# One stage by groups of five tiles between the relational and the last pass of a graph network

**Trace summary.** One profiled execution on the slowest core, in us unless ns is written; L12 is line 12 of the kernel. 1 busy time (PEld: TensorE's weight loads), 2 busy tenths in 40 slices (PEclk: granted clock), 3 DMA queues, 4 the chain that ended last, 5 costly groups with the idle time before them and its releaser, 6 DMA issues. The chain is left out here.

```text
span 6097.8 us, 108003 instructions
## 1 busy us (share of the span) xinstructions
PE 4407.6 (72%) x22268; PEld 3531.9 (58%) x22269; DVE 3446.1 (57%) x9237; ACT 1756.7 (29%) x5329; POOL 3093.7 (51%) x3449
## 2 busy tenths in 40 slices
PE   5888875777777777777778455566957778477876
PEld 3566654666656666666667344564846566255654
DVE  7777764555555555555555556555245557544445
ACT  0444431111122222222222100002245556255554
POOL 0455545555455554555455565545655551055553
PEclk9999988999988888888889677777967778666666
DMA  1333337444334333153331565531453333133333
GB/s 45 106 109 110 110 91 159 122 108 111 84 99 143 98 105 102 56 164 93 102 108 32 178 212 175 171 111 60 147 151 80 80 81 95 57 81 78 80 78 75
DMA packets 648659, 647.56 MB, mean 106 GB/s; under 512 B 312822, under 2 KB 554676, under 8 KB 648532
## 3 DMA queue, kind: packets, MB, share of 16 engines
q0 software_dynamic: 145968, 374.55, 21.8%
q1 hardware_dynamic: 404580, 217.37, 13.3%
q10 hardware_dynamic: 97984, 54.35, 3.0%
HBM read 468.24 MB, written 176.82 MB: 106 GB/s over the span
## 5 line engine op out<-in xcount | busy, mean ns | idle before, releaser
L930 POOL DMA_INDIRECT G<-h_dram,idx x1572 | 1505.4, 958 | 1232.8 <-DVE prodm L1187 434.8
L1105 PE MATMUL ps_a<-hotm,msg 128*128 128x128 f32 x4716 | 837.3, 312 | 326.7 <-DVE arena L1194 192.9
L1105 PEld LDWEIGHTS ps_a<-hotm,msg 128*128 128x128 f32 x4716 | 784.4, 220 | 488.0 <-issue 205.8
L1093 PE MATMUL ps_e<-nnw,attT 128*128 128x256 f32 x2358 | 835.8, 442 | 241.8 <-ACT attT L1126 112.8
L1194 DVE TENSOR_TENSOR arena<-ps_a,arena 128x256 f32 x1404 | 589.8, 420 | 569.3 <-PE ps_a L1105 239.5
L930 POOL DMA_INDIRECT G<-feat_dram,idx x420 | 398.3, 948 | 566.7 <-POOLq L242 239.0
L1140 ACT ACTIVATE msg<-prodm 128x256 f32<-128x256 f32 x786 | 327.3, 417 | 1068.3 <-DVE prodm L1187 499.1
L742 POOL DMA_INDIRECT rec_dram<-rec,pos x392 | 377.6, 963 | 507.5 <-ACT rec L613 410.5
L1093 PEld LDWEIGHTS ps_e<-nnw,attT 128*128 128x128 f32 x2358 | 415.2, 220 | 303.4 <-ACT attT L1126 129.2
L1372 PE MATMUL ps_a<-arena 128*128 128x128 f32 x1572 | 320.5, 369 | 284.6 <-issue 169.3
L1671 POOL DMA_INDIRECT arena<-rel_dram,idx x393 | 375.2, 955 | 277.7 <-DVE msg L1845 184.2
(11 more groups left out here) (344 smaller groups left out, 7977.5 us busy)
## 6 DMA issues: line engine op xcount, KB each, us to landing
gate<-rec_dram SPq DMA_DIRECT2D x126, 384.0 KB
G<-msg_dram SPq DMA_DIRECT2D x300, 128.0 KB
msg_dram<-msg ACTq DMA_DIRECT2D x270, 128.0 KB
rel_dram<-stage SPq DMA_DIRECT2D x25, 1040.0 KB
G<-h_dram,idx POOLq DMA_INDIRECT x1572
aT<-edge_attr SPq DMA_DIRECT2D x98, 128.0 KB
msg_dram<-arena ACTq DMA_DIRECT2D x90, 128.0 KB
attT<-attT_dram SPq DMA_DIRECT2D x74, 144.0 KB
```

The source lines that it names most:

```text
L930: pool.indirect_dma_start(G[:, n % width, :], None, table, bass.IndirectOffsetOnAxis(ap=idx[:, which, n:n + 1], axis=0)).then_inc(sem(f"sw ...
L1093: t.matmul(ps_e[s % BANKS][:], attT[:, s // HU, s % HU, :], nnw[:], start=True, stop=True).then_inc(sem("ew"), 1)
L1105: last = t.matmul(ps_a[s % BANKS][:, h, :], of[:, h * P:(h + 1) * P], hot[:, s, :], start=True, stop=True)
```

**Old kernel.**

| what | value |
|---|---|
| median of 3 runs | 6114.06 us (6106.98 to 6127.68) |
| profiled execution: time, span | 6099.62 us, 6097.8 us |
| mean granted TensorE clock | 0.817 of full speed |
| PE, DVE, ACT, POOL busy, share of the span | 72%, 57%, 29%, 51% |
| last accumulation of the relational pass | at 5206.4 us |
| softmax's sum and factors (DVE, ACT, PE) | 5214.8 to 5221.2 us |
| ScalarE `hs` activation of a tile; copy to `cur` | 0.61 us; 0.33 us (5 in 1.63 us) |
| statistics to variance; root to `nmr`, all tiles | 1.2 us; 1.4 us (5250.1 to 5251.5) |
| `arena` zeroed in the weights' block | 5.47 us |
| weights' products, sums and `ew` (DVE) | 5284.3 to 5290.8 us |
| last pass: GpSimd's first gather; DVE's first score | 5321.8 us; 5337.9 us |

**Reference program.**

```python
h = jnp.maximum(_layernorm(x, axis=-1), 0.0)
x = x + _L2_gnn_ref(h, L2_gnn_W, L2_gnn_a_src, L2_gnn_a_dst, edge_index, edge_type_8)
h = jnp.maximum(_layernorm(x, axis=-1), 0.0)
x = x + _L3_gnn_ref(h, edge_index, edge_weight, L3_gnn_Ws, L3_gnn_bs, L3_gnn_aw, L3_gnn_ab)

# L2: one softmax over all edges, then a sum into the receiving nodes
attn = jax.nn.softmax(jax.nn.leaky_relu(attn_src + attn_dst, negative_slope=0.2), axis=0)
out = jax.ops.segment_sum((h_src * attn[:, :, None]).reshape(-1, OUT_DIM), dst, num_segments=num_nodes)

# L3: features of every node, a score of every edge, a weighted mean at the source nodes
feats = jnp.einsum('nd,hdo->hno', x, Ws) + bs[:, None, :]
a_s = jnp.einsum('hno,ho->hn', feats, aw_src)
a_d = jnp.einsum('hno,ho->hn', feats, aw_dst)
score = a_s[:, src] + a_d[:, dst] + aw_e[:, None] * elem[None, :] + ab[:, None]
w = jnp.exp(-jax.nn.relu(score / 20.0))
out = seg(w * feats[:, dst]) / seg(w)
```

**Patch.** The scaling and adding leave the block after the relational pass, which now hands over only `factor`; `normalize()` is no longer called here, and the features' block goes. One unrolled block does all by groups of TG = 5 tiles: VectorE scales, adds, takes statistics and variance; ScalarE takes the root, writes `hs` and copies both PSUM results; TensorE transposes, multiplies, and adds the bias with a matmul of one row of ones. `hs` is not stored to DRAM, and `hT` is not written. The L3 weights are loaded by the sync engine during the relational pass, and VectorE forms their products in the block after it. The sum of the last pass is zeroed at the start of that pass.

```diff
+        def group_variance(v, step, g, stats, mean, var, t0):
+            at = slice(g * TG, (g + 1) * TG)
+            m0, m1, s0, s1 = (stats[:, at, k] for k in (1, 4, 2, 5))
+            v.tensor_tensor(mean[:, at], m0, m1, ALU.add)
...
+        def group_root(g, var, rstd):
+            nc.scalar.activation(rstd[:, at], var[:, at], ACT.Sqrt).then_inc(sem("root"), 1)
+        def normalized(u, hs, rstd, nmr):
+            nc.scalar.activation(hs[:, u % TG:u % TG + 1, :], X[:, u:u + 1, :], ACT.Relu, bias=nmr[:, u:u + 1],
+                                 scale=rstd[:, u:u + 1]).then_inc(sem("h"), 1)
+        def turn_rows(u, hs, ps_t):
+            s, to = u % TG, ps_t[u % len(ps_t)]
+            nc.tensor.transpose(to[:, 0, :], hs[:, s, 0:P], ident[:])
+            nc.tensor.transpose(to[:, 1, :], hs[:, s, P:D], ident[:]).then_inc(sem("turned"), 1)
...
 # relational pass, sync engine, after the stores to kept_d; VectorE sets W3's constant columns
+                            for h in range(DH):
+                                sp.dma_start(W3[:, h, 0:D1]..., L3_gnn_Ws[...]).then_inc(sem("w_in"), 16)
...
 # block after the relational pass, VectorE
                             v.tensor_tensor(rise, rise, most[:, 0:1, :]..., ALU.subtract).then_inc(sem("lowered"), 1)
+                            for m in range(2):
+                                for j in range(DH + 1):
+                                    v.tensor_tensor(scratch[:, m, j, :]..., W3[:, j, 0:D1]..., aw[:, m, :]..., ALU.mult)
...
+                            for m in range(2):
+                                dot = v.tensor_reduce(W3[:, :, D1 + m * NH:D1 + (m + 1) * NH], scratch[:, m, :, :]..., AX.X, ALU.add)
+                            step(dot)
+                            v.tensor_tensor(W3[:, DH, D1 + NH:WC3], W3[:, DH, D1 + NH:WC3], ab[:], ALU.add)
...
-                            step(v.tensor_tensor(tiles_at, tiles_at, most[:, 2:3, :].to_broadcast([P, T, NH]), ALU.mult))
-                            parts = accr.rearrange("p t (h d) -> p (t h) d", h=NH)
-                            step(v.tensor_tensor(parts, parts, tiles_at..., ALU.mult))
-                            step(v.tensor_tensor(X[:], X[:], accr, ALU.add))
+                            v.tensor_tensor(factor[:], tiles_at, most[:, 2:3, :].to_broadcast([P, T, NH]), ALU.mult)
...
 # the new block; HELD = 10 buffers of stage, 2 of ps_t, 4 of ps_f; CUR, FEAT, STAGE = 1, 2, 3
+                        def _(dve):
+                            for g in range(T // TG):
+                                at = slice(g * TG, (g + 1) * TG)
+                                step(v.tensor_tensor(parts, parts, factor[:, at, :]..., ALU.mult))
+                                step(v.tensor_tensor(X[:, at, :], X[:, at, :], accr[:, at, :], ALU.add))
+                                if g > 0:
+                                    scale(g - 1)
+                                for t in range(g * TG, (g + 1) * TG):
+                                    v.bn_stats(stats[:, t:t + 1, :], X[:, t:t + 1, :]).then_inc(sem("stats"), 1)
+                                dve.wait_ge(sem("stats"), (g + 1) * TG)
+                                group_variance(v, step, g, stats, mean, var, t0)
+                                if g > 1:
+                                    taken(g - 2)
+                            v.tensor_copy(idx[:, 1, 0:NC2], meta2[:, :, 1])
+                            scale(T // TG - 1)
+                            v.tensor_tensor(ew[:], ..., ALU.mult)
+                            taken(T // TG - 2)
+                            taken(T // TG - 1)
+                        def _(act):
+                            for t in range(T + STAGE):
+                                g, s = divmod(t, TG)
+                                if t == 0 or s == TG - 2 and t < T - TG:
+                                    g = 0 if t == 0 else g + 1
+                                    act.wait_ge(sem("var"), g + 1)
+                                    group_root(g, var, rstd)
+                                if t < T:
+                                    act.wait_ge(sem("norm"), t // TG + 1)
+                                    if t >= TG:
+                                        act.wait_ge(sem("turned"), t - TG + 1)
+                                    normalized(t, hs, rstd, nmr)
+                                u = t - CUR
+                                if 0 <= u < T:
+                                    act.wait_ge(sem("turned"), u + 1)
+                                    if u >= TG:
+                                        act.wait_ge(sem("rows"), u - TG + 1)
+                                    nc.scalar.copy(cur[:, u % TG, :], ps_t[u % 2][:]...).then_inc(sem("cur"), 1)
+                                u = t - STAGE
+                                if 0 <= u < T:
+                                    act.wait_ge(sem("rows"), u + 1)
+                                    if u >= HELD:
+                                        act.wait_ge(sem(f"feat_out{u % HELD}"), u // HELD * 16)
+                                        act.wait_ge(sem("as"), u // TG - 1)
+                                    nc.scalar.copy(stage[:, u % HELD, :], ps_f[u % 4][:]).then_inc(sem("staged"), 1)
+                        def _(pe):
+                            for t in range(T + FEAT):
+                                if t < T:
+                                    pe.wait_ge(sem("h"), t + 1)
+                                    if t >= 2:
+                                        pe.wait_ge(sem("cur"), t - 1)
+                                    turn_rows(t, hs, ps_t)
+                                u = t - FEAT
+                                if u >= 0:
+                                    if u >= 4:
+                                        pe.wait_ge(sem("staged"), u - 3)
+                                    nc.tensor.matmul(ps_f[u % 4][:], ones[0:1, 0:P], W3[0:1, DH, :], start=True, stop=False)
+                                    pe.wait_ge(sem("cur"), u + 1)
+                                    for h in range(DH):
+                                        last = nc.tensor.matmul(ps_f[u % 4][:], cur[:, u % TG, h * P:(h + 1) * P], W3[:, h, :],
+                                                                start=False, stop=(h == DH - 1))
+                                    last.then_inc(sem("rows"), 1)
...
 # last pass, VectorE
+                            v.memset(acc3, 0.0).then_inc(sem("zeroed"), 1)
+                            dve.wait_ge(sem("zeroed"), 1)
...
-        relational_attention()
-        normalize()
-        distance_attention()
+        with ExitStack() as ctx:
+            W3 = sb(ctx, "W3", [P, DH + 1, WC3])
...
+            relational_attention(W3, aw, awe, ab, factor)
+            distance_attention(W3, awe, factor)
```

More of the change, by code:

```diff
@@ L901, in normalize, with group_scale @@
                 clear_semaphores()
+        def group_variance(v, step, g, stats, mean, var, t0):
+            at = slice(g * TG, (g + 1) * TG)
+            m0, m1, s0, s1 = (stats[:, at, k] for k in (1, 4, 2, 5))
+            v.tensor_tensor(mean[:, at], m0, m1, ALU.add)
+            v.tensor_tensor(t0[:, at], m0, m1, ALU.subtract)
+            step(v.tensor_tensor(var[:, at], s0, s1, ALU.add))
+            v.tensor_scalar(mean[:, at], mean[:, at], 0.5, None, ALU.mult)
+            step(v.tensor_tensor(t0[:, at], t0[:, at], t0[:, at], ALU.mult))
+            step(v.tensor_scalar(t0[:, at], t0[:, at], 0.25, EPS, ALU.mult, ALU.add))
+            v.scalar_tensor_tensor(var[:, at], var[:, at], 1.0 / D, t0[:, at], ALU.mult, ALU.add).then_inc(sem("var"), 1)
+        def group_scale(v, step, g, mean, var, rstd, nmr, t0):
+            at = slice(g * TG, (g + 1) * TG)
+            step(v.reciprocal(rstd[:, at], rstd[:, at]))
+            step(v.tensor_tensor(t0[:, at], rstd[:, at], rstd[:, at], ALU.mult))
+            step(v.tensor_tensor(t0[:, at], t0[:, at], var[:, at], ALU.mult))
+            step(v.tensor_scalar(t0[:, at], t0[:, at], -0.5, 1.5, ALU.mult, ALU.add))
+            step(v.tensor_tensor(rstd[:, at], rstd[:, at], t0[:, at], ALU.mult))
+            v.scalar_tensor_tensor(nmr[:, at], mean[:, at], -1.0, rstd[:, at], ALU.mult, ALU.mult).then_inc(sem("norm"), 1)
+        def group_root(g, var, rstd):
+            at = slice(g * TG, (g + 1) * TG)
+            nc.scalar.activation(rstd[:, at], var[:, at], ACT.Sqrt).then_inc(sem("root"), 1)
[6 more added lines that the diff above has]
+            nc.tensor.transpose(to[:, 1, :], hs[:, s, P:D], ident[:]).then_inc(sem("turned"), 1)
         def one_hot_distance(act, chunk, column, dist):
@@ L1472, in gated, with relational_attention @@
                     clear_semaphores()
-        def relational_attention():
+        H1 = HD + 1
+        D1 = NH * H1
+        FC = D1 + NH
+        WC3 = D1 + 2 * NH
+        def relational_attention(W3, aw, awe, ab, factor):
             WC = D + 2 * NH
@@ L1680, in _ @@
```

(107 more changed lines are left out.)

**Effect.** The edit hardly moved the run time (+0.22%).

The changed kernel takes 6133.46 us (median of 28 runs), the kernel before 6118.49 us (median of 29). The ratio is 1.0022, with a 95% interval of 1.0015 to 1.0030: slower by some 13.5 us, where 30 us less were forecast. One run of each kernel was disturbed and is left out of the ratio.

A forecast was written before the change was run, and what follows sets the result against it. It took no engine to bound the stretch between the passes throughout; overlapping makes the stage 62 us instead of 93, products cost 4 us, 30 us gained: 6084 us, 6066 to 6105 us eight times in ten.

The forecast's parts named there:

- the price of the bias: New stage, TensorE: the bias as a third matmul pair, three times 0.45 us a tile at the full clock.
- a low clock at first: New stage: an allowance, with hand-overs and the last store, within the 62 us forecast for the stage.
- The term for TensorE, 42 us: New stage: three matmul pairs of 0.45 us plus about 0.35 us of transposes, 1.7 us a tile, 42 us.
- The other side: New stage: TensorE stays at the low clock, 3.2 us a tile, stage 91 us, 6135 us; no chance of its own.
- The sum of the overlap: Between the passes: overlapped stage 62 us instead of 93, products 4 us, first gather near 5292, 30 us gained.
- The head start before the first tile: Start of the new stage: two groups scaled and one measured before the first tile, about 11 us.
- The weights' products: Ahead of the new stage: the products of weights move there and cost 4 us.
- What sets a tile: New stage: TensorE has most work, 42 us, against VectorE's 41 us and ScalarE's 36 us.
- VectorE's large work: New stage: scaling and adding about 13.7 us and statistics 12.2 us, of 41 us for VectorE in all.
- the zeroing: Last pass: 5.5 us of zeroing moves to where VectorE waits for gathered rows anyway.

**Why the prediction was wrong.**

The main cause of the measured outcome is the bias matmul on one row of the array. With it TensorE's clock was granted at 0.50 (1.2 of 2.4 GHz) for the whole of the new stage, although by the profile it was busy for 78 of 78 us between 5252 and 5330. A tile took 3.69 us, and the stretch between the passes, from the first work after the relational pass to the first gather of the last pass, 119.4 us instead of 107.0. With the bias spread over 128 equal rows of 1/128, and besides only one small tile of constants filled at the stage's start, the clock was 1.00, a tile took 1.57 us, the stretch 70.0 us, and the kernel 6072.14 us, 0.9929 of the kernel before (0.9912 to 0.9947) instead of 1.0022. The one-row matmul put into the old kernel's features' block, where there are no transposes, held that at 0.50 too (it had 0.91 without) and made a tile 3.27 us instead of 0.90. The stretch grew from 107.0 to 164.1 us, and the kernel took 6183.52 us, ratio 1.0102 (1.0076 to 1.0128).

Point by point:

- **The step that failed** is the price of the bias. The forecast took it as "a third matmul pair" at "three times 0.45 us a tile at the full clock", with only "a low clock at first". That is right for a bias at full height: at a clock of 1.00 the three pairs took 0.45 us each (from 5275.74 to 5276.19 for the bias). But the forecast took the clock from the old features' block, where only full-height matmuls ran, as if any matmul earned it. The term for TensorE, 42 us, came out at about 25 x 3.69 = 92 us.
- **The other side was named, with another ground, and its total was luck.** It said that TensorE would stay at the low clock, with 3.2 us a tile, a stage of 91 us and 6135 us. It took this from the old normalizing window, granted 0.67, where TensorE only transposed; but with the same transposes the kernel with the full-height bias reached 1.00. Its parts were off as well. A tile took 3.69 us: at the low clock the one-row pair took 1.19 us, not twice 0.45, and the two feature pairs 1.94 us, not 1.8; the stage took 105 us to its last copy (5235.52 to 5340.15). By its own terms the stage and the products came out at about the time before (91 + 4 us against 93), so some 19 of its 21 us of loss had to come from a slower last pass, which it did not price; that pass took 750.5 us against 750.7. A time over 0.3% slower had a chance of 5%; the measured 0.22% lies within 0.3%, which had 20%.
- **The sum of the overlap held**, once the clock was there. The forecast had 30 us gained (its terms, 93 - 62 - 4, give 27; it started from 5226 us, from where the first gather was 95.8 us away and not 93); the kernel with the full-height bias gained 37.0 us in this stretch of the trace and 40 us by its median. The head start before the first tile, forecast at 11 us, was 10.0 us with either bias. The weights' products, forecast at 4 us, added 3.5 us (9.97 us from the copy of `most` to the next block's first work, against 6.44 us to the same scaling before). A tile was forecast at 1.7 us by TensorE and took 1.57 us.
- **What sets a tile then** is TensorE, as the forecast had it. At the full clock and with the full-height bias the 1.57 us are its starts added up, 0.22 + 3 x 0.45 us; ScalarE's three operations take 1.34 us a tile, and it is ScalarE that waits for TensorE before the copy to `stage`, 0.3 to 0.6 us. With the bias cut to 4 of 268 columns a tile still took 1.58 us, because the short pair cost 0.32 us and the rest of TensorE's work 0.15 us more than with the full-height bias. Why the rest took longer was not tested.
- **VectorE's large work and the zeroing** were near the forecast. The scaling, adding and statistics took 23.6 us, forecast at 13.7 + 12.2. Zeroing took 5.47 us in the last pass, from 5346.11 to 5351.6, and VectorE's first score came 15.2 us after the first gather (before, 16.0 us), so it cost nothing. Loading the weights in the relational pass shows no cost: from first to last accumulation 716.5 us, and 714.5 us with the full-height bias, against 715.6 us before.

The page of the Trainium skill on this, "TensorE: Matmul & The Clock Gate", in "Part 1: The HAM clock gate", says that the throttled state is the default and that "activity releases the throttle". For full-height matmuls this case's traces agree: the old features' block began at 0.50 and was granted 1.00 from 5297.5 us on, 5 us after its first matmul. For a stage with nearly a third of TensorE's time in one-row matmuls they do not, if activity is read as busy time: 78 us of it on end did not release the throttle.

**What to carry to other kernels.**

A matmul on one row costs no less than a full-height one on the same columns, and may besides cost the clock of everything around it; when a bias or a broadcast goes to TensorE as a row of ones, spread it over the full height (here 1/128 in every row, for equal rows of the bias), or leave it to the engine that empties PSUM, as the kernel before did with VectorE. Before a busy TensorE is priced at the full clock, look at what rows its work uses ("1*128" in a row) and not at its busy share. When a stage comes out at twice its estimate, read its granted clock first: here one window, busy 20.00 of 20.00 at 0.50, told the cause.

**What the runs showed of the hardware.**

- TensorE, by the profile busy without a pause, stayed at 1.2 GHz as long as 1.19 of every 3.69 us (and, without transposes, 1.19 of every 3.27 us) were one-row matmuls, for 78 and 82 us. With the same columns at full height it reached 2.4 GHz some 5 us after its first transpose (0.55 over 5254 to 5259, 1.00 after). Between the two the rows used, the weights loaded for them and the values (1 or 1/128) changed together, and no run tells these apart.
- One-row matmuls of 4 columns instead of 268 did no harm: 0.99. Nor did half the height in another stage: between 100 and 650 us of the kernel before, matmuls on 64 rows (L642, marked "64*128") are 96.5 of TensorE's 461.5 busy us, and the clock is 0.95; but they come in turns on the two halves of the rows, so this is no clean test of the height. Where between these shares and heights it turns was not measured.
- At the low clock the one-row pair took 1.19 us, against 0.97 us for a full-height feature pair (1.94 for two) and 0.89 us for the full-height bias pair in its place (5256.44 to 5257.33, ahead of the rise of the clock). Its first pass starts 0.35 us after the transpose's start. The share of the weight load in that was not taken apart.
